# A stack of local-attention layers rebuilt: 32-query blocks, block-diagonal keys and values, queries turned in PSUM, keys turned on GpSimd

## The chip, the cores and the metric

One Trainium2 chip, eight cores on two dies. Each core computes one of the eight sequences (256 tokens of 128 features, float32); there is no traffic between cores. The metric is the device time of the slowest core, in microseconds.

## What is computed

Four levels of "half feed-forward, attention, half feed-forward" around a residual. Level 2's two half steps are each a whole stack of six layers, and this stack is what the change is about. Shortened:

```python
def attn_layer(x, Wqkv, qs, ksc, Wo):            # 16 heads of 64, n = 256
    q, k, v = split(x @ Wqkv)
    q, k = l2norm(q) * qs, l2norm(k) * ksc       # per head
    q = q * cos * scale + rotate_half(q) * sin * scale
    k = k * cos / scale + rotate_half(k) * sin / scale
    # each query sees itself and the 32 keys before it
    attn = softmax(where(mask, -max, 8 * q @ k.T))
    return (attn @ v) @ Wo

for i in range(6):
    x = attn_layer(shift_tokens(x), ...) + x
    x = (a * gelu(gate)) @ W2 + b2 + x           # a, gate = split(layernorm(shift_tokens(x)) @ W1 + b1)
```

`shift_tokens` takes the upper 64 features from the token before.

## The kernel before

`program` runs the levels one after the other; `stage_stack` (L2152) is called twice. A stack is cut into 12 steps: 6 layers times 2 halves of 128 tokens. Every engine gets one hand-written order, a `body(s)` per step, and in it two steps are interleaved: the back part of step `e = s` (attention, output, layer norm, feed-forward) and the front part of step `u = s + 1` (projections, norms, rotation, turning to features on partitions). Body -1 has only a front part, body 11 only a back part, so 11 bodies are full. Front of u needs z of step u - 2 (the same half, one layer earlier), written at the end of the body before. Engines meet through counted semaphores (`att`).

Front part of a step. PE's `project` (L2295) makes q, k, v, each 128 x 1024, in the two-bank PSUM tile `wide`, one after the other; ACT's `copy_raw` copies q and k to SBUF (`raw`, L2491) and squares them (L2498). POOL's `by_cos` (L2629) multiplies by the cosines, DVE's `by_sin` (L2694, two pieces) by the sines with the halves of a head swapped, `sum_turns` (L2703) adds both, `scale` (L2682) multiplies by the reciprocal norm. The norm goes over DVE (`norms`, reduction L2710, clamp L2715), ACT (logarithm and exponential, L2519 and L2521) and POOL (`refine`, four small operations, L2637 to L2643). PE turns q and k (`turn_qk`, L2313) and ACT copies them to `qT` and `kT` (L2512).

Back part. Queries go in blocks of 64, so a block reaches 96 keys. Eight pairs of heads form two teams. `score(step, m)` adds the mask band by a matmul against the identity, then does 16 matmuls of 64 x 64 by 96 or 64 keys (L2334), one for each pair, block and head. DVE's `shift` (L2722 maximum, L2726 subtraction) and ACT's exponential (L2528) follow; DVE's `sum_probs` (L2734, L2736) gives the reciprocal of the sums, and POOL's `normal_probs` (L2648) multiplies the probabilities by it. PE turns them (`turn_probs`, L2350), ACT copies them (L2535), and `weigh` (L2365) multiplies by the windows of v, which SP has gathered by DMA (`windows`, L2267). The context comes out with features on partitions, is copied (`ctxT`, L2543) and goes into `output` (L2390). Then follow the residual `zc` (L2743), a turn to tokens (L2398), statistics, POOL's power for `rstd` (L2654), normalization (L2759), a turn back (L2403), `normed` (L2551), the up matmuls (L2412), gelu (L2566), `gated` (L2766), `down` (L2419) and z (L2777).

`fill` and `fill_turn` (L2375, L2381) are matmuls of the identity whose results nobody reads, 11 to a body.

Ahead of `stage_stack` runs other work; the first stage, `stage_moe` at level 0, starts with a layer norm whose `xn` (L672) waits for POOL's power (L636).

## Time and profile before

Three runs: 1168.33, 1198.46 (the median) and 1263.4 us. The page shows one profiled execution on its slowest core. Its own time stands nowhere but in its span, 1162.0 us; the other cores took 1131.8 to 1141.5 us, and this one had a mean granted clock of 0.860 where they had 0.880 to 0.888.

| | PE | DVE | ACT | POOL |
|---|---|---|---|---|
| busy, us | 957.5 | 693.1 | 520.2 | 317.7 |
| share of the span | 82% | 60% | 45% | 27% |

A row of the timeline gives the start in us, the duration, the engine, the line of the kernel, the operation with output and inputs, and the count of instructions that were merged; in brackets the idle time ahead and what ended it. A float32 matmul is two instructions. "PEld" is the loading of weights, which overlaps with matmuls. Granted clock 1.00 is 2.4 GHz, 0.50 is 1.2 GHz.

### The profile page before, as it was taken

The page shows a single profiled execution, that of the slowest core. Times are in us where ns is not written, and L with a number is a line of the kernel's source. Part 1 is how long each engine was busy: PE and PEld are TensorE (multiplying, and loading weights), DVE is VectorE, ACT ScalarE, POOL GpSimd, SP SyncE. Part 2 cuts the span into 40 slices and gives each one's busy share as a digit, 9 for nine tenths or more (in the row PEclk, how much of TensorE's full clock was granted, in tenths as well). Part 3 has the DMA queues.
Part 4 walks back from the last instruction along what each step waited for, and adds up shares of the span by engine and source line. Part 5 has one row for each costly group of instructions (what it writes and reads, how often), then busy time and mean ns, then how long its engine had stood idle before and what let it go on. Part 6 is the DMA issues. An engine that isn't in the chain of part 4 may idle for free. (4 is left out here: it accounts for less than half of the span.)

```text
span 1162.0 us, 20676 instructions; the slowest of 8 cores (1131.8 to 1162.0 us)
## 1 busy us (share of the span) xinstructions
PE 957.5 (82%) x7984; PEld 720.7 (62%) x7984; DVE 693.1 (60%) x1152; ACT 520.2 (45%) x867; POOL 317.7 (27%) x369
## 2 busy tenths in 40 slices
PE   6898958468888888888799488888888888599988
PEld 5775937246666666666666266666666666485647
DVE  1442232378888888888441578888888888351114
ACT  2412421345655556565422256666655565322212
POOL 0000012234444444444110344444444444101000
PEclk8998979688998889898889689898989888796559
DMA  6060010011313131311150011313131311120000
GB/s 192 15 202 1 1 33 2 0 24 28 116 28 115 28 115 28 115 28 24 28 200 1 0 24 28 115 29 122 36 121 38 114 24 28 42 86 12 0 1 5
DMA packets 24463, 62.45 MB, mean 54 GB/s; under 512 B 5800, under 2 KB 9136, under 8 KB 24368
## 3 DMA queue, kind: packets, MB, share of 16 engines
q1 hardware_dynamic: 24368, 61.14, 17.5%
q8 instruction: 64, 1.05, 0.4%
q14 instruction: 31, 0.25, 0.1%
HBM read 43.70 MB, written 0.13 MB: 38 GB/s over the span
## 5 line engine op out<-in xcount | busy, mean ns | idle before, releaser
L2648 POOL TENSOR_TENSOR stage_probs<-stage_probs,stage_rsum 128x768 f32<-128x768 f32 x48 | 70.6, 1471 | 264.6 <-DVE stage_rsum L2736 264.6
L2682 DVE TENSOR_TENSOR stage_qk<-stage_qk,stage_rnorm 128x1024 f32<-128x1024 f32 x48 | 110.1, 2293 | 20.6 <-POOL stage_rnorm L2643 20.6
L2694 DVE TENSOR_TENSOR stage_halves<-stage_raw,stack_tables 128x512 f32<-128x512 f32 x96 | 110.7, 1191 | 15.0 <-ACT stage_raw L2491 15.0
L2629 POOL TENSOR_TENSOR stage_halves<-stage_raw,stack_tables 128x1024 f32<-128x1024 f32 x48 | 114.2, 2379 | 15.3 <-ACT stage_raw L2491 15.3
L2365 PE MATMUL stage_pv<-stage_probsT,stage_v_win 96*64 96x64 f32 x1536 | 77.2, 266 | 5.7 <-ACT stage_probsT L2535 4.0
L2381 PE MATMUL stage_turn<-ident 128*128 128x128 f32 x468 | 81.1, 293 | 0.0
L2381 PEld LDWEIGHTS stage_turn<-ident 128*128 128x128 f32 x468 | 68.0, 200 | 20.8 <-issue 15.1
L2365 PEld LDWEIGHTS stage_pv<-stage_probsT,stage_v_win 96*64 96x64 f32 x1536 | 66.4, 174 | 21.2 <-ACT stage_probsT L2535 16.9
L2350 PE MATMUL stage_score_psum<-ident,stage_probs 128*96 128x128 f32 x192 | 36.3, 351 | 51.8 <-POOL stage_probs L2648 51.8
L2313 PE MATMUL stage_turn<-ident,stage_qk 128*128 128x128 f32 x384 | 61.1, 283 | 17.2 <-DVE stage_qk L2682 16.5
L2390 PE MATMUL stage_f_psum<-stage_ctxT,stack_wo 128*128 128x128 f32 x384 | 73.5, 369 | 0.0
L2390 PEld LDWEIGHTS stage_f_psum<-stage_ctxT,stack_wo 128*128 128x128 f32 x384 | 68.1, 275 | 2.5
L2512 ACT ACTIVATE stage_qT<-stage_turn 128x512 f32<-128x512 f32 x48 | 28.7, 597 | 90.2 <-PE stage_turn L2313 90.2
L2350 PEld LDWEIGHTS stage_score_psum<-ident,stage_probs 128*96 128x96 f32 x192 | 27.0, 159 | 55.7 <-POOL stage_probs L2648 55.0
L1186 ACT ACTIVATE stage_probs<-stage_ring 128x768 f32<-128x768 f32 (+1 forms) x24 | 21.2, 883 | 88.6 <-PE stage_ring L1050 88.5
L2528 ACT ACTIVATE stage_probs<-stage_shifted 128x768 f32<-128x768 f32 x48 | 40.5, 844 | 43.2 <-DVE stage_shifted L2726 43.2
L2734 DVE TENSOR_REDUCE stage_sums<-stage_probs 128x8 f32<-128x768 f32 x48 | 45.4, 947 | 23.6 <-ACT stage_probs L2528 23.6
L533 PE MATMUL stage_h_psum<-stage_xT,experts_w_up 128*128 128x256 f32 x192 | 55.2, 416 | 4.4 <-DMA experts_w_down<-in_L_w_down 3.7
L2703 DVE TENSOR_TENSOR stage_qk<-stage_halves 128x1024 f32<-128x1024 f32 x48 | 58.3, 1214 | 0.0
L2313 PEld LDWEIGHTS stage_turn<-ident,stage_qk 128*128 128x128 f32 x384 | 45.3, 146 | 19.3 <-DVE stage_qk L2682 17.7
L2710 DVE TENSOR_REDUCE stage_norm<-stage_square 128x16 f32<-128x1024 f32 x48 | 57.3, 1193 | 0.0
L2722 DVE TENSOR_REDUCE stage_negmax<-stage_score_psum 128x8 f32<-128x768 f32 x48 | 45.1, 939 | 16.7 <-PE stage_score_psum L2334 16.7
(318 smaller groups left out, 2024.3 us busy)
## 6 DMA issues: line engine op xcount, KB each, us to landing
stage_v_win<-stage_v SPq DMA_DIRECT2D x36, 256.0 KB, 3.5
stack_wq<-in_T_wq SPq DMA_DIRECT2D x12, 512.0 KB, 5.4
stack_wk<-in_T_wk SPq DMA_DIRECT2D x12, 512.0 KB, 6.5
stack_wv<-in_T_wv SPq DMA_DIRECT2D x12, 512.0 KB, 7.0
stack_wo<-in_T_wo SPq DMA_DIRECT2D x12, 512.0 KB, 8.0
stage_v_win<-stage_v SPq DMA_DIRECT2D x12, 384.0 KB, 4.0
stack_w<-in_T_w SPq DMA_DIRECT2D x12, 341.0 KB, 7.1
stage_v_win<-stage_v SPq DMA_DIRECT2D x24, 128.0 KB, 2.9
```

The source lines that it names most:

```text
L533: ins = nc.tensor.matmul(h_psum[n % banks][:, :], w_up[:, e, c * P:(c + 1) * P], xT[:, step % 2, :], start=True, stop=True)
L2313: ins = nc.tensor.transpose(turn[:, j * P:(j + 1) * P], qk[:, chunk, pair * P:(pair + 1) * P], chip.ident[:, :])
L2350: ins = nc.tensor.transpose(turned_probs(n)[0:REACH, 2 * j + h, :], probs[:, n // 2, h, (n % 2) * 2 + j, :], chip.ident[:, :])
L2365: ins = nc.tensor.matmul(pv_psum[h * LD:(h + 1) * LD, at:at + QBLOCK], v_win[:, layer_of(step) % 2, block, 2 * (2 * n + j) + h, :], probsT ...
L2381: nc.tensor.matmul(turn[:, (n % 4) * P:(n % 4 + 1) * P], chip.ident[:, :], chip.ident[:, :], start=True, stop=True)
L2390: ins = nc.tensor.matmul(out_psum, weight("wo", step)[:, c, :], ctxT[:, c, :], start=c == 0, stop=c == LPAIRS - 1, skip_group_check=True)
L2629: nc.gpsimd.tensor_tensor(to, heads, cos, ALU.mult).then_inc(att["by_cos"], 1)
L2648: nc.gpsimd.tensor_tensor(probs[:, m], probs[:, m], rsum[:, m].to_broadcast([P, 2, GROUPED, REACH]), ALU.mult)\
L2682: nc.vector.tensor_tensor(heads, heads, rnorm[:, n, :].rearrange("p (h o) -> p h o", o=1).to_broadcast([P, LH, LD]), ALU.mult).then_inc(at ...
L2694: ins = nc.vector.tensor_tensor(out[:, :, to], heads[:, :, source], sin[:, :, to].to_broadcast([P, LH, LD // 2]), ALU.mult)
L2703: nc.vector.tensor_tensor(qk[:, n, :], halves[:, n, 0, :], halves[:, n, 1, :], ALU.add).then_inc(att["turn_sum"], 1)
L2710: nc.vector.tensor_reduce(norm2[:, n, :], square[:, n, :].rearrange("p (h d) -> p h d", d=LD), AX.X, ALU.add)\
```

## The change

Both stacks are rewritten on every engine; nothing outside them changes but two `memset` instructions in the first stage.

- **Blocks of 32 queries**, which reach 64 keys. The two heads of a pair are done in one matmul: `kT` holds each head's keys in its own 64 partitions and zeros in the others, so 128 partitions by (2 heads x 64 keys) give both heads' scores. A team is still 16 matmuls, now with 32 queries stationary and 128 columns moving. The same holds for `v_win`, whose two heads stand block-diagonally in 128 partitions. The zeros are written once, by POOL, in the first stage (`clear`).
- **Values by DMA**: 8 transfers for the first half of a layer, 10 for the second, where it was 3.
- **Probabilities** are 512 columns a team instead of 768, are turned in 4 transposes a team instead of 8 and not multiplied by the reciprocal sums. The context comes out with tokens on partitions; DVE's `normal_context` multiplies it by the reciprocals and PE turns it (8 transposes).
- **Order of projections**: k, q, v instead of q, k, v, q in PSUM banks of its own.
- **q** isn't copied to SBUF. ACT squares it from PSUM; DVE multiplies by sines from PSUM to SBUF, by cosines in place in PSUM, adds in PSUM and scales to SBUF. PE turns it back into the same banks.
- **k** is copied to SBUF; sines, sum and scaling run on POOL beside the cosines, and so do both clamps.
- **The fill matmuls** are gone, and so is the `memset` at the start of each stack.

```diff
@@ -642,6 +642,8 @@
+            if angles:
+                chip.stack.clear(pool)
...
-QBLOCK = 64
+QBLOCK = 32
...
@@ -2290,133 +2306,137 @@
...
+                for i in range(GROUPED):
+                    for b in range(BLOCKS):
+                        first = t * P + b * QBLOCK
+                        seen = slice(max(first - WINDOW, 0), first + QBLOCK)
...
+                                               qT[:, GROUPED * m + i, block_of(b)], kT[:, GROUPED * m + i, :, seen],
...
+                for j in range(GROUPED):
+                    for b in range(BLOCKS):
+                        ins = nc.tensor.matmul(tiles4(context_psum[:, :])[block_of(b), j, :], probsT[:, m, j, block_of(b)],
+                                               v_win[:, half_of(step), b, :, GROUPED * m + j, :], start=True, stop=True, skip_group_check=True)
...
@@ -2619,34 +2621,53 @@
...
+            def sin_of_k(step):
+
+                heads, out = by_head(raw_k[:, :]), by_head(sin_k[:, :])
...
+                    ins = nc.gpsimd.tensor_tensor(out[:, :, into], heads[:, :, source], sin[:, :, into].to_broadcast([P, LH, LD // 2]), ALU.mult)
...
+            def scale_k(step):
+
+                pool.wait_ge(*att("rnorm", step, NTH["k"] + 1))
...
+                nc.gpsimd.tensor_tensor(by_head(rows_k[:, :]), by_head(sum_k[:, :]), by, ALU.mult).then_inc(att["rows_k"], 1)
...
@@ -2656,84 +2677,86 @@
...
+            def cos_of_q(step):
+
+                dve.wait_ge(*att("by_sin", step, 1))
...
+                nc.vector.tensor_tensor(by_head(flat(q_psum)), by_head(flat(q_psum)), cos, ALU.mult).then_inc(att["turned_q"], 1)
...
+            def normal_context(step, m):
+
+                dve.wait_ge(*att("pv", step, m + 1))
+                dve.wait_ge(*att("rsum", step, m + 1))
+                nc.vector.tensor_tensor(context[:, m], by_head(context_psum[:, :]), rsum[:, m].to_broadcast([P, GROUPED * 2, LD]), ALU.mult)\
+                  .then_inc(att["normal"], 1)
```

POOL in one full body, before. `stage_refined` and `stage_rnorm` are the refinement of the reciprocal norm (of k of step e first, then of q of step u), `stage_halves` the cosine product.

```order
L2637 TENSOR_TENSOR stage_refined<-stage_clamped,stage_root 128x16
L2639 TENSOR_TENSOR stage_refined<-stage_refined,stage_root 128x16
L2641 TENSOR_SCALAR stage_refined<-stage_refined 128x16
L2643 TENSOR_TENSOR stage_rnorm<-stage_refined,stage_root 128x16
L2648 TENSOR_TENSOR stage_probs<-stage_probs,stage_rsum 128x768
L2629 TENSOR_TENSOR stage_halves<-stage_raw,stack_tables 128x1024
L2648 TENSOR_TENSOR stage_probs<-stage_probs,stage_rsum 128x768
```

POOL in one full body of the change, up to the power for the layer norm (`stage_rstd`).

```order
L2629 TENSOR_TENSOR stage_cos_k<-stage_raw_k,stack_tables 128x1024
L2637 TENSOR_TENSOR stage_sin_k<-stage_raw_k,stack_tables 128x16x32 x2
L2657 TENSOR_SCALAR stage_clamped_k<-stage_norm_k 128x16
L2644 TENSOR_TENSOR stage_sum_k<-stage_cos_k,stage_sin_k 128x1024
L2664 TENSOR_TENSOR stage_refined_k<-stage_clamped_k,stage_root_k 128x16
L2666 TENSOR_TENSOR stage_refined_k<-stage_refined_k,stage_root_k 128x16
L2668 TENSOR_SCALAR stage_refined_k<-stage_refined_k 128x16
L2670 TENSOR_TENSOR stage_rnorm_k<-stage_refined_k,stage_root_k 128x16
L2657 TENSOR_SCALAR stage_clamped_q<-stage_norm_q 128x16
L2652 TENSOR_TENSOR stage_rows_k<-stage_sum_k,stage_rnorm_k 128x1024
L2675 TENSOR_TENSOR stage_rstd<-stage_var,minus_half 128x1
```

The whole rotation of k now stands on POOL ahead of the power.

ACT in the change, from the layer norm's scaling (`stage_fxnT`) to the first exponential of the next body:

```order
L2556 ACTIVATE stage_fxnT<-stage_context_psum,stack_cols 128x128
L2534 ACTIVATE stack_kT<-stage_turn 64x4x128 x2
L2572 ACTIVATE stage_gelu<-stage_team_psum,stack_cols 128x128 x2
L2572 ACTIVATE stage_gelu<-stage_team_psum,stack_cols 85x128
L2520 ACTIVATE stage_v<-stage_kv_psum 128x1024
L2534 ACTIVATE stack_kT<-stage_turn 64x4x128 x2
L2526 ACTIVATE stage_qT<-stage_q_psum 128x512 x2
L2565 ACT_TABLE_LOAD
L2539 ACTIVATE stage_probs<-stage_shifted 128x512
```

Before, one copy of q stood between `stage_fxnT` and `stage_v`, and one copy of k behind the gelus ahead of the table load, with the last copy of k behind it:

```order
L2551 ACTIVATE stage_fxnT<-stage_f_psum,stack_cols 128x128
L2512 ACTIVATE stage_qT<-stage_turn 128x4x128
L2505 ACTIVATE stage_v<-stage_wide 128x1024
L2566 ACTIVATE stage_gelu<-stage_f_psum,stack_cols 128x128 x2
L2566 ACTIVATE stage_gelu<-stage_f_psum,stack_cols 85x128
L2512 ACTIVATE stage_kT<-stage_turn 128x4x128
L2560 ACT_TABLE_LOAD
L2512 ACTIVATE stage_kT<-stage_turn 128x4x128
L2528 ACTIVATE stage_probs<-stage_shifted 128x768
```

All six copies of turned q and k now stand between the layer norm and the next scores.

## Rows read from the trace of the kernel before

**Rows 1.** Stretches, core 0: us; busy PE, PEld, DVE, ACT, POOL; granted clock; DMA

```profile
216.00:246.00 30.00, 14.64 (x46) 8.54 (x46) 16.90 (x19) 9.46 (x18) 11.35 (x15) 0.66 0.00 0
331.43:359.64 28.21, 24.71 (x236) 19.12 (x234) 23.14 (x32) 16.65 (x28) 11.72 (x13) 0.88 0.12 30
```

**Rows 2.** Instructions by line (ns min/median/max, first to last start); then timeline

```profile
L2212 POOL MEMSET stage_zc<- x2: 102/102/103, 217.6 to 644.1; 128x2 f32 x2
L2785 DVE SCALAR_TENSOR_TENSOR x_all<-stage_wide,x_all x2: 423/424/425, 583.8 to 1009.2; 128x256 f32<-128x256 f32 x2
...
247.98 0.96 DVE L2722 TENSOR_REDUCE stage_negmax<-stage_score_psum 128x8 f32<-128x768 f32 x1 [3.56 <-PE stage_score_psum L2334]
...
557.33 0.96 DVE L2722 TENSOR_REDUCE stage_negmax<-stage_score_psum 128x8 f32<-128x768 f32 x1 [0.44 <-PE stage_score_psum L2334]
```

**Rows 3.** Timeline of one body: start, us, engine, line, operation [idle before <-releaser]

```profile
333.23 1.88 PE L2303 MATMUL stage_wide<-stack_wq,stage_z 128*128 128x512 f32 x4
...
335.37 0.89 PE L2334 MATMUL stage_score_psum<-stage_kT,stage_qT 64*64 64x96 f32 x32
...
338.16 2.36 POOL L2629 TENSOR_TENSOR stage_halves<-stage_raw,stack_tables 128x1024 f32<-128x1024 f32 x1
...
338.40 3.27 DVE L2694 TENSOR_TENSOR stage_halves<-stage_raw,stack_tables 128x512 f32<-128x512 f32 x2
...
342.85 1.47 POOL L2648 TENSOR_TENSOR stage_probs<-stage_probs,stage_rsum 128x768 f32<-128x768 f32 x1 [2.33 <-DVE stage_rsum L2736]
...
344.37 1.08 PE L2350 MATMUL stage_score_psum<-ident,stage_probs 128*96 128x128 f32 x8 [2.34 <-POOL stage_probs L2648]
```

**Rows 4.** Stretches, PE only: us, busy, granted clock, DMA

```profile
342.10:344.40 2.30, 0.03 (x1) 1.00 0.00 0
347.80:351.40 3.60, 3.60 (x19) 0.50 0.00 0
```

**Rows 5.** Instructions by line, DVE

```profile
L2694 DVE TENSOR_TENSOR stage_halves<-stage_raw,stack_tables x96: 677/701/2839, 228.8 to 969.0; 128x512 f32<-128x512 f32 x96
L2682 DVE TENSOR_TENSOR stage_qk<-stage_qk,stage_rnorm x48: 1224/2284/3372, 236.4 to 979.1; 128x1024 f32<-128x1024 f32 x48
L2726 DVE TENSOR_TENSOR stage_shifted<-stage_score_psum,stage_negmax x48: 956/957/958, 249.0 to 988.6; 128x768 f32<-128x768 f32 x48
```

**Rows 6.** Groups by line and form, POOL: xcount, busy us, mean ns, idle

```profile
L2641 POOL TENSOR_SCALAR stage_refined<-stage_refined 128x16 f32<-128x16 f32 x48 | 36.3, 757 | 4.2
...
L2654 POOL TENSOR_TENSOR stage_rstd<-stage_var,minus_half 128x1 f32<-128x1 f32 x24 | 13.1, 544 | 107.2 <-DVE stage_var L2753 107.2
```

**Rows 7.** Timeline of the first attention stage, PE

```profile
94.53 0.86 PE L1070 MATMUL stage_pvT<-stage_probs,stage_v 128*32 128x256 f32 x16
```

**Rows 8.** Groups by line and form, PE: fill matmuls on turn

```profile
L2381 PE MATMUL stage_turn<-ident 128*128 128x128 f32 x468 | 81.1, 293 | 0.0
```

**Rows 9.** Groups by line and form, ACT

```profile
L2491 ACT ACTIVATE stage_raw<-stage_wide 128x1024 f32<-128x1024 f32 x48 | 48.5, 1010 | 11.6 <-PE stage_wide L2303 11.6
...
L2512 ACT ACTIVATE stage_qT<-stage_turn 128x512 f32<-128x512 f32 x48 | 28.7, 597 | 90.2 <-PE stage_turn L2313 90.2
```

**Rows 10.** Instructions by line, entry of a stack; then timeline of the start

```profile
L2216 POOL MEMSET stage_v_win<- x2: 1794/1794/1795, 219.4 to 645.9; 32x2048 f32 x2
L2249 DVE TENSOR_SCALAR stage_tokens<-x_all,stage_norm_moments,stage_norm_rstd x4: 1601/1698/1796, 219.5 to 646.3; 128x128 f32<-128x128 f32 x4
...
8.09 0.60 DVE L672 TENSOR_SCALAR stage_xn<-x_all,stage_norm_moments,stage_norm_rstd 128x128 f32<-128x128 f32 x2 [0.81 <-POOL stage_norm_rstd L636]
...
12.35 0.44 PE L498 MATMUL stage_turn<-ident,stage_xn 128*128 128x128 f32 x2 [0.86 <-DMA experts_beta<-in_L_beta]
...
18.88 6.63 PE L533 MATMUL stage_h_psum<-stage_xT,experts_w_up 128*128 128x256 f32 x16 [1.35 <-DMA experts_w_down<-in_L_w_down]
```

**Rows 11.** Timeline, SP; then the page's DMA issues (KB, us to landing)

```profile
328.96 1.83 SPq L2267 DMA_DIRECT2D stage_v_win<-stage_v  x3
...
stage_v_win<-stage_v SPq DMA_DIRECT2D x36, 256.0 KB, 3.5
```

More of the change, by code:

```diff
@@ L99, in __init__ @@
         self.loop = Signals(nc, ctx, "loop", seeded=True, **dict.fromkeys(loop_names, 0))
-        self.once = Signals(nc, ctx, "once", **dict.fromkeys(["loaded", "fixed", "set", "reduced", "chain", "tables", "entered", "angled", "left"] + [f"experts{n}" for n in range(LOADS)], 0))
+        self.once = Signals(nc, ctx, "once", **dict.fromkeys(["loaded", "fixed", "set", "reduced", "chain", "tables", "entered", "angled", "left", "cleared"] + [f"experts{n}" for n in range(LOADS)], 0))
         self.layer = Signals(nc, ctx, "layer", **STACK_LAYER)
@@ L2110 @@
     TABLE_LOADS = 64
+    CLEARED = 2
     def __init__(self, chip, ctx):
@@ L2215, in _ @@
                   .then_inc(att["rstd"], 1)
-                nc.gpsimd.memset(v_win[0:WINDOW, :, 0, :, :], 0.0).then_inc(once["set"], 1)
                 pool.wait_ge(*once("set", 1))
@@ L2292, in _ @@
         def _(pe):
-            def project(step, n):
-                if n == 0:
-                    pe.wait_ge(*att("z", step, 2))
-                    pe.wait_ge(*att("v", step))
-                else:
-                    pe.wait_ge(*att("raw", step, n))
-                name = ("wq", "wk", "wv")[n]
-                pe.wait_ge(*ready(name, step))
-                for c in range(2):
-                    ins = nc.tensor.matmul(wide[:, c, :], z[:, here(step)], weight(name, step)[:, c * 512:(c + 1) * 512], start=True, stop=True)
-                ins.then_inc(att["proj"], 1)
@@ L2371, in fill @@
-            def fill(s, done, ahead, count):
-                pe.wait_ge(*att("probsT", max(s, 0), done * runs(s) + ahead * runs(s + 1)))
-                for n in range(count):
-                    nc.tensor.matmul(flip[:, (n % 4) * P:(n % 4 + 1) * P], chip.ident[:, :], chip.ident[:, :], start=True, stop=True)
-            def fill_turn(s, done, ahead, count):
-                pe.wait_ge(*att("qkT", max(s, 0), done * runs(s) + ahead * runs(s + 1)))
-                for n in range(count):
-                    nc.tensor.matmul(turn[:, (n % 4) * P:(n % 4 + 1) * P], chip.ident[:, :], chip.ident[:, :], start=True, stop=True)
@@ L2383, in output, with project, project_k @@
-            def output(step, j):
-                pe.wait_ge(*att("ctxT", step, j + 1))
-                if j == 0:
-                    pe.wait_ge(*att("z", step, 4))
+            def project(step, bank, n):
+                pe.wait_ge(*ready("w" + n, step))
+                for c in range(2):
+                    ins = nc.tensor.matmul(bank[:, c, :], z[:, here(step)], weight("w" + n, step)[:, c * 512:(c + 1) * 512], start=True, stop=True)
+                ins.then_inc(att["proj"], 1)
+            def project_k(step):
+                pe.wait_ge(*att("z", step, 2))
+                pe.wait_ge(*att("v", step))
+                project(step, kv_psum, "k")
@@ new lines, in turn_context, with output @@
+            def turn_context(step, m):
+                pe.wait_ge(*att("normal", step, m + 1))
+                for j in range(GROUPED):
+                    ins = nc.tensor.transpose(team_psum[:, m, j * P:(j + 1) * P],
+                                              context[:, m, 2 * j:2 * j + 2, :].rearrange("p h d -> p (h d)"), chip.ident[:, :])
+                ins.then_inc(att["ctxT_psum"], 1)
+            def output(step, m):
+                pe.wait_ge(*att("ctxT", step, m + 1))
+                if m == 0:
@@ new lines, in copy_qT, with copy_kT @@
+            def copy_qT(step, m):
+                act.wait_ge(*att("qT_psum", step, m + 1))
+                act.wait_ge(*att("scores", step, m + 1 - TEAMS) if step else att("scores", step))
+                nc.scalar.activation(qT[:, pairs_of(m), :], tiles4(q_psum[:, m, :]), ACT.Copy).then_inc(att["qT"], 1)
+            def copy_kT(step, m):
+                act.wait_ge(*att("kT_psum", step, m + 1))
+                act.wait_ge(*att("scores", step, m + 1 - TEAMS) if step else att("scores", step))
+                for h in range(2):
+                    lane = slice(h * LD, (h + 1) * LD)
+                    nc.scalar.activation(kT[lane, pairs_of(m), h, here(step)], tiles4(turn[:, :])[lane], ACT.Copy).then_inc(att["kT"], 1)
@@ L2545, in normed, with copy_ctxT @@
+            def copy_ctxT(step, m):
+                act.wait_ge(*att("ctxT_psum", step, m + 1))
+                nc.scalar.activation(ctxT[:, pairs_of(m), :], tiles4(team_psum[:, m, :]), ACT.Copy).then_inc(att["ctxT"], 1)
             def normed(step):
@@ new lines, in sin_of_k @@
+            def sin_of_k(step):
+                heads, out = by_head(raw_k[:, :]), by_head(sin_k[:, :])
+                sin = tables[:, layer_of(step), 3, half_of(step):half_of(step) + 1, :]
+                for half in range(2):
+                    into, source = (slice(0, LD // 2), slice(LD // 2, LD))[::1 if half == 0 else -1]
+                    ins = nc.gpsimd.tensor_tensor(out[:, :, into], heads[:, :, source], sin[:, :, into].to_broadcast([P, LH, LD // 2]), ALU.mult)
+                ins.then_inc(att["turned_k"], 1)
```

546 lines of the change are left out of this document (259 added, 287 removed).

## The prediction

> **What bounds the kernel now.** I read the busy shares by stretch first. Then the ends of the two stacks: 217.6 to 584.2 us, and 644.1 to 1009.6 us, together 732 of 1162 us [rows 2]; nearly all of the change is in them. In one body PE is busy 24.7 of 28.2 us and DVE 23.1, ACT 16.7, POOL 11.7 [rows 1]: no engine is full, so the body is set by a chain. Its length comes from the first `negmax` reduction of the first body and that of the last one in stack one: (557.33 - 247.98)/11 = 28.12 us a body. Ahead of them stand 30.4 us of entry and first front half, behind them 26.9 us of last body and exit [rows 2].
>
> The chain is in the timeline of one body [rows 3]. PE projects q (1.88 us), then scores team 1 (335.37). DVE shifts it and at 338.40 starts the sine products of q, which take 3.27 us for the pair; only behind them can it sum the probabilities of team 1. POOL multiplies them by the reciprocal (342.85, 1.47 us), and PE, empty since 342.1, turns them at 344.37. This gap is followed by half clock: granted 0.50 (the 1.2 GHz level) from 347.8 to 351.4, after 2.30 us with 0.03 us of work [rows 4]. Sixteen output matmul instructions fall into it.
>
> Two of DVE's rows are long for another reason. The sine product is 677 ns at its shortest and 2839 at its longest; the scaling by the norm is 1224 at its shortest, 2284 in the median and 3372 at its longest [rows 5]. The long sine pair lies beside POOL's cosine product (338.16, 2.36 us) [rows 3]. The shift, which reads PSUM and a small SBUF operand, is 956 to 958 ns in all 48 cases [rows 5]. So DVE waits for POOL when both its big inputs lie in SBUF: 3.27 - 2 x 0.68 = 1.9 on the sines, and twice 2.28 - 1.22 on the scalings, together 4.0 us a body. The Trainium skill ("SBUF — State Buffer", Who interferes with whom) says that a DVE instruction with two SBUF inputs contends with a GpSimd instruction that reads SBUF, and that whoever starts first keeps the shared port. These rows agree.
>
> **The change, part by part, for one body.** t = 0 is the end of team 0's scores.
>
> DVE. Rotation of k leaves (two sine halves, a sum, a scaling); both clamps leave; q reads PSUM. What is left, from [rows 5] by element count (512 elements 0.68, 1024 about 1.21): two shifts 2 x 1.37, two sums with reciprocals 2 x 0.88, two norms 2.4, two context scalings 2 x 0.68, q's sines 1.36, cosines, sum and scaling 3.6, and some 3.6 of the unchanged small ones: 16.8 us instead of 23.1. For q with one operand in PSUM and one in SBUF the trace has no row of this size. Below: no wait for POOL, as the shift. Above: the waits stay, +4. I take the lower end, since the shift is the nearest row.
>
> POOL. It loses two multiplications of probabilities (2 x 1.47) and q's cosine product, and gains k's sines, sum and scaling and both clamps. One 1024-element product is 2.36 [rows 3]. Two sine halves: 2.36 (strided chunks of 32; above, 3.8 if they keep DVE's ratio of worst to best). Sum 2.36, scaling between 1.96 (768 elements in 1.47 us, by element) and 2.36; I take 2.36. A clamp or a correction is 757 ns in the mean [rows 6] but those are slowed by the same port; 0.22 where nothing disturbs, which I take, since DVE no longer reads two big SBUF operands. Sum: 4 x 2.36 + 2 clamps 0.4 + 8 small ones 1.8 + power 0.54 + gaps 1.1 = 13.3 us, up from 11.7, and now in a row.
>
> PE. Per team 16 matmuls (32 instructions) of 32 rows by 128 columns, for scores and for weighing, against 16 of 64 by 96 before (0.89 us, [rows 3]). The nearest row is the attention stage's: 16 instructions of form 128*32 with 256 columns in 0.86 us [rows 7], 54 ns each; at half the columns 27 ns, so 32 take 0.87 to 1.1 us; above, 1.7 at no gain from fewer columns. I take 1.1 and 0.25 for the mask. The Trainium skill ("TensorEngine Tiling (Array Packing)", Tiling Modes) gives four independent tiles at 128x32, and says that a change of tiling mode drains the engine. The row above shows neither a drain nor a loss beside its neighbours. Turned probabilities fall from 16 to 8, 8 context turns come, and all fill matmuls go (468 instructions of 293 ns in the mean on `turn` alone, [rows 8]); they fill waiting time only. PE's work is near 18.3 us at full clock: projections 5.6, scores 2.7, 32 turns 3.4, weighing 2.2, outputs 1.8, up and down 2.0, two small turns 0.6 (turns and outputs from the 1.08 us of 8 turns [rows 3]).
>
> ACT. Copies of 512 elements are 0.597, of 1024 1.01 [rows 9]. It loses one 1024 copy (q) and two probability copies; k's copies become four half-partition ones (2.4 us instead of 1.2; same free size, so same time). Sum about 16.5, unchanged.
>
> **The new chain.** k projected, copied by ACT: 3.15. POOL: cosines 5.6, sines 8.0, clamp 8.3, sum 10.7, refinement 11.9, clamp 12.2, scaling 14.6, then the power for the layer norm 15.2. That power is queued behind the scaling of k; DVE's variance is ready at about 13.9 by the other route (q projected 5.3, weighing 6.4, team 1 weighed 8.6, contexts turned 10.0, output 11.8, sum 12.7, statistics 13.9), so it waits 0.7 us, and normalize, ACT's fxnT and the gate wait behind it. Then normalize 15.7, turn 16.05, fxnT 16.6, k's copies 17.8, gelus 18.65, v 19.7, k's second copies 20.9, q's first copy 21.5, scores of the next team 0 22.9. The z of this step is ready at about 20.7, ahead of that. So 22.9 us a body with full clock.
>
> Clock. PE now idles 0.8 us at 6.8, 0.8 at 12, 0.8 at 14.6 and 1.6 at 19.8, none as long as the 2.3 us of [rows 4], but the fills are gone. I take one fall per body as now; on the path lie then one score pass and one group of up matmuls, 1.3 us more: 24.2.
>
> Sum over 22 full bodies: 22 x (28.12 - 24.2) = 86. Last bodies, where no front half competes: about 22.5 plus exit instead of 26.9, twice 4. Entry: the two token operations take 1698 ns each beside a `memset` of 1794, where the same operation in the start's normalization takes 0.60 for a pair [rows 10]; the `memset` is gone, and I take twice 2 for entry and first front half, of which 1.2 is this wait and the rest DVE's waits for POOL. Together 98. Against it stand the two new memsets in the first MoE stage: 12288 elements a partition at 1794/2048 ns = 10.8 us on POOL right behind the power, beside the normalization (8.09 in this trace). As the tokens wait for their `memset`, so would it, and the transposes, at 12.35 us now, would come at 19.2; 3.3 us later the expert matmuls could start, at 22.5 rather than 18.88: 3.6 us lost, between 0 and 3.6. Net -94.
>
> The profiled execution has a span of 1162.0, and the fastest shown run is 1168.3, so some 6 us lie around the span: 1068 + 6 = 1074. The median shown, 1198.5, is 2.6% above the fastest; from it the same saving gives 1104. I predict 1085, 11 above the lower, since a median can hold a disturbed run; the rivals below get the same 17 us over their span.
>
> **Rivals.** (a) No fall of the clock: 22.9 a body, 29 us less: 1056. For it: no gap of 2.3 us. Against: the fills held PE busy, and are gone.
> (b) The windows of values. They go out as 8 or 10 transfers a step rather than 3, and three take 1.82 us to issue [rows 11], 0.6 each: ten 6 us from 19.7, and landed some 3.5 us later (the same rows), 29.2. Weighing of the next body wants them at 22.9 + 5.3 = 28.2. One us late against 0.7 of slack; with slower POOL products and q's waits kept the body is 26.5 and the time 1135.
> (c) Slower than before: without fills PE stays at half clock. The first front half, where PE worked 14.6 of 30 us, had 0.66 granted [rows 1]. On the two routes, 0.7 us apart, lie 12.3 us of PE work (projections 3.5, scores 2.6, turns 2.6, weighing 2.2, outputs 0.9, up 0.5). All of it at half clock: 22.9 + 12.3 - 0.7 = 34.5 a body, 22 x 6.4 = 141 slower, less 8 at the ends: 1312. It decides from 5.2/12.3 = 42% of that work at half clock.
> (d) The POOL chain merely replaces the old one: sines at 3.8, small ops at 0.5 as now, a late window: 28 a body, and only the ends gain: 1168, no change against the fastest run shown.
> [...]
>
> **How the numbers follow.** Forecast 0.42, (a) 0.25, (b) 0.18, (c) 0.07, (d) 0.08. 2% is about what a measurement of this kernel can tell. Faster 0.85, same 0.07, slower 0.08. The range goes from (a), with the lighter k scaling, at 1040, to (b) with a slowish median, 1150; it leaves out (c) and (d).
>
> **What would show it.** In the trace after: `negmax` starts of team 0 about 24 us apart; DVE's q products at 1.2 us whatever POOL does; POOL's four big operations near 2.36 and busy some 13 us a body; `rstd` waiting behind `rows_k`; weighing released by ACT, not by a DMA; mean granted clock of a body near 0.9. The prediction falls if the sines on POOL cost much over 1.2 us each, if q's rows in PSUM are slow, or if the granted clock falls under 0.8.

## The result and the profile after

The changed kernel took 1010.1 us (1009.7 to 1012.6 in three executions), the kernel before 1168.3 and 1168.6 beside it: a ratio of 0.864, 95% interval 0.860 to 0.868, 13.6% less. The prediction was 1085, range 1040 to 1150: right in sign, far too small in size. The profiled execution has a span of 1010.7 us and took 1012.6.

Part of this is not the change. Windows of the last stage, kernel before, core 0 (the core of the page) and then core 3 (start and end in us, length; busy PE, PEld, DVE, ACT, POOL with instructions; granted clock; DMA):

```profile
1009.60:1162.00 152.40, 131.48 (x644) 94.87 (x644) 47.14 (x141) 35.66 (x61) 7.54 (x7) 0.70 0.09 28
...
1010.00:1131.80 121.80, 101.79 (x644) 78.57 (x644) 47.35 (x141) 35.62 (x61) 7.53 (x7) 0.91 0.11 34
```

The same 644 matmul instructions take 131.5 us at 0.70 and 101.8 at 0.91. In many executions of either kernel some cores run this stage so, the slowest core is then 25 to 30 us later, and the experiments below are told by executions without such a core. Those of before took 1143.0 to 1145.6. Measured against them, the change itself is worth about 134 us; some 25 of the 158 belong to this stage, which the change does not touch.

The page after, core 4: busy time, against 957.5, 693.1, 520.2 and 317.7 us before on PE, DVE, ACT and POOL, and the group of `weigh`:

```profile
PE 812.0 (80%) x7364; PEld 584.4 (58%) x7364; DVE 528.4 (52%) x1080; ACT 486.5 (48%) x841; POOL 323.7 (32%) x441
...
L2389 PE MATMUL stage_context_psum<-stack_v_win,stage_probsT 128*32 128x128 f32 x1536 | 55.3, 288 | 24.0 <-ACT stage_probsT L2544 16.5
```

Windows after, core 4: entry and first front half, the 11 full bodies, last body with exit, then one full body. The first and the last answer to [rows 1].

```profile
220.79:249.69 28.90, 14.44 (x64) 8.06 (x64) 8.73 (x14) 10.67 (x19) 11.87 (x18) 0.62 0.07 18
249.69:495.18 245.49, 209.81 (x2311) 143.00 (x2311) 176.30 (x308) 170.29 (x286) 128.68 (x176) 1.00 0.32 88
495.18:522.63 27.45, 17.74 (x151) 13.71 (x150) 8.98 (x22) 7.35 (x14) 0.55 (x1) 0.64 0.11 29
317.00:339.24 22.24, 19.12 (x215) 13.07 (x212) 16.01 (x28) 15.61 (x27) 11.70 (x16) 1.00 0.22 54
```

249.69 and 495.18 are the starts of the first and the last `negmax` of team 0, as in [rows 2]. A full body takes (495.18 - 249.69)/11 = 22.32 us instead of 28.12. Most bodies take 22.14; the longest, 22.9, waits for the windows of v (below, rival (b)). Granted clock is 0.99 or 1.00 in every full body of both stacks, where one body of before had 0.88. Entry with first front half is 28.9 us (30.4 before); last body and exit, up to the start of the stack's last operation, 27.4 (26.5 before). So the full bodies give 22 x 5.8 = 128 us, and the ends 2 x (1.5 - 0.9) = 1.

One full body after, timeline (start, us, engine, line), the chain that the prediction followed:

```profile
320.17 2.36 POOL L2629 TENSOR_TENSOR stage_cos_k<-stage_raw_k,stack_tables 128x1024 f32<-128x1024 f32 x1 [9.53 <-ACT stage_raw_k L2498]
...
322.49 2.51 POOL L2637 TENSOR_TENSOR stage_sin_k<-stage_raw_k,stack_tables 128x512 f32<-128x512 f32 x2
...
325.37 2.37 POOL L2644 TENSOR_TENSOR stage_sum_k<-stage_cos_k,stage_sin_k 128x1024 f32<-128x1024 f32 x1
...
329.17 1.90 POOL L2652 TENSOR_TENSOR stage_rows_k<-stage_sum_k,stage_rnorm_k 128x1024 f32<-128x1024 f32 x1
...
330.92 0.15 DVE L2776 TENSOR_SCALAR stage_var<-stage_moments 128x1 f32<-128x1 f32 x1
...
331.15 0.55 POOL L2675 TENSOR_TENSOR stage_rstd<-stage_var,minus_half 128x1 f32<-128x1 f32 x1
...
332.57 0.46 ACT L2556 ACTIVATE stage_fxnT<-stage_context_psum,stack_cols 128x128 f32<-128x128 f32 x1 [1.69 <-PE stage_context_psum L2420]
...
335.00 1.02 ACT L2520 ACTIVATE stage_v<-stage_kv_psum 128x1024 f32<-128x1024 f32 x1
...
337.13 1.09 ACT L2526 ACTIVATE stage_qT<-stage_q_psum 128x512 f32<-128x512 f32 x2
...
338.11 1.08 PE L2366 MATMUL stage_team_psum<-stack_kT,stage_qT 128*32 128x64 f32 x32
```

The next cosine product starts at 342.31, so the period here is 342.31 - 320.17 = 22.14 us. POOL works in one row from 320.17 to 331.07. The variance is ready at the same moment (330.92 + 0.15), and the power follows at 331.15. Behind it ACT works almost without a pause until `qT` ends at 338.22; then come the scores, the projection of k, its copy, and POOL again. DVE's sine pair of q takes 1.28 us and the cosines 1.23 while POOL is in its sum or behind it.

### The profile page after: what moved, and what is told of

It reads as the page before. It is cut to its first block and busy times, and to the rows that moved or that the text cites. A ratio compares the mean times of both kernels' runs of the same rounds, so it can differ in the third digit from the quotient of the medians.

```text
span 1010.6 us, 19145 instructions; the slowest of 8 cores (999.2 to 1010.7 us)
## 1 busy us (share of the span) xinstructions
PE 810.9 (80%) x7364; PEld 583.7 (58%) x7364; DVE 528.4 (52%) x1080; ACT 486.8 (48%) x841; POOL 323.8 (32%) x441
## 5 line engine op out<-in xcount | busy, mean ns | idle before, releaser
L2629 POOL TENSOR_TENSOR stage_cos_k<-stage_raw_k,stack_tables 128x1024 f32<-128x1024 f32 x24 | 56.7, 2360 | 227.2 <-ACT stage_raw_k L2498 227.2
L2389 PE MATMUL stage_context_psum<-stack_v_win,stage_probsT 128*32 128x128 f32 x1536 | 54.4, 284 | 24.8 <-ACT stage_probsT L2544 16.5
L2637 POOL TENSOR_TENSOR stage_sin_k<-stage_raw_k,stack_tables 128x512 f32<-128x512 f32 x48 | 60.0, 1271 | 0.0
L2534 ACT ACTIVATE stack_kT<-stage_turn 64x512 f32<-64x512 f32 x96 | 56.7, 591 | 6.9 <-PE stage_turn L2348 5.7
L2644 POOL TENSOR_TENSOR stage_sum_k<-stage_cos_k,stage_sin_k 128x1024 f32<-128x1024 f32 x24 | 56.7, 2363 | 1.9
L2313 PE MATMUL stage_kv_psum<-stack_wk,stage_z 128*128 128x512 f32 x96 | 51.4, 661 | 3.8 <-PEq L2213 3.8
L2366 PE MATMUL stage_team_psum<-stack_kT,stage_qT 128*32 128x128 f32 (+1 forms) x1536 | 53.6, 274 | 0.0
L2407 PE MATMUL stage_team_psum<-stage_ctxT,stack_wo 128*128 128x128 f32 x384 | 50.4, 286 | 0.0
L546 PEld LDWEIGHTS stage_o_psum<-experts_w_down,stage_hidden 128*128 128x128 f32 x384 | 47.3, 192 | 1.8 <-DVE stage_hidden L739 0.5
L546 PE MATMUL stage_o_psum<-experts_w_down,stage_hidden 128*128 128x128 f32 x384 | 47.9, 275 | 0.1
L2348 PE MATMUL stage_turn<-ident,stage_rows_k 128*128 128x128 f32 x192 | 30.9, 286 | 19.7 <-POOL stage_rows_k L2652 17.1
L2758 DVE TENSOR_TENSOR stage_context<-stage_context_psum,stage_rsum 128x512 f32<-128x512 f32 x48 | 33.2, 691 | 22.8 <-PE stage_context_psum L2389 22.7
```

The lines of the kernel that those rows point to most:

```text
L546: ins = nc.tensor.matmul(o_psum[e % 2][:, t, :], hidden[:, e % 2, c, t * P:(t + 1) * P], w_down[:, e, c, :], start=c == 0, stop=c == chunk ...
L2313: ins = nc.tensor.matmul(bank[:, c, :], z[:, here(step)], weight("w" + n, step)[:, c * 512:(c + 1) * 512], start=True, stop=True)
L2366: ins = nc.tensor.matmul(scores(m)[block_of(b), 2 * i:2 * i + 2, REACH - (seen.stop - seen.start):REACH], qT[:, GROUPED * m + i, block_of( ...
L2389: ins = nc.tensor.matmul(tiles4(context_psum[:, :])[block_of(b), j, :], probsT[:, m, j, block_of(b)], v_win[:, half_of(step), b, :, GROUPE ...
L2407: ins = nc.tensor.matmul(out_psum, weight("wo", step)[:, c, :], ctxT[:, c, :], start=c == 0, stop=c == LPAIRS - 1, skip_group_check=True)
L2534: nc.scalar.activation(kT[lane, pairs_of(m), h, here(step)], tiles4(turn[:, :])[lane], ACT.Copy).then_inc(att["kT"], 1)
```

## The experiments

All are the whole program on eight cores. The body is read as above, from the first to the last `negmax` of team 0 in the first stack. A time given without a range is that of one execution.

**Before without its fills.** The calls of `fill` and `fill_turn` in the stack are gone.

```diff
-                fill_turn(s, 4, 0, 3)
```

> The kernel before without its 11 fill matmuls a body in both stacks. My forecast's step: the fills were not what set the clock in the kernel before, one fall a body stays with or without them, so 28.1 us a body stays within 0.5 and the time within 1% of before. Rival (the fills hold the clock): PE's gaps around the projections grow, the granted clock of a body falls from 0.88 to 0.75 or less, a body takes 30 us or more, the time is 40 us or more above before (ratio 1.03 or more).

1146.8 and 1147.3 us, against 1143.0 of before; body 28.16 us, granted clock 0.88 for 0.90. Windows of its full bodies, then those of before (core 3):

```profile
254.95:564.71 309.76, 245.81 (x2333) 171.45 (x2334) 254.94 (x341) 184.57 (x297) 128.93 (x143) 0.88 0.22 62
...
248.90:558.09 309.19, 266.92 (x2575) 201.60 (x2576) 254.77 (x341) 184.85 (x297) 128.92 (x143) 0.90 0.22 62
```

21 us of PE work less in 11 bodies, 0.02 of clock less, and the same length, so my forecast's step held. Two single bodies of before (core 3) say the same of the clock:

```profile
389.73:417.79 28.06, 24.74 (x235) 18.74 (x236) 23.16 (x32) 16.85 (x27) 11.72 (x13) 0.88 0.12 31
445.86:473.92 28.06, 23.38 (x235) 17.56 (x236) 23.16 (x32) 16.74 (x27) 11.73 (x13) 0.94 0.13 33
```

Neither the fills nor the second fall of the clock were on the path of a full body of before. The last body became 1.2 us longer.

**Before without the multiplication of the probabilities.**

```diff
-                nc.gpsimd.tensor_tensor(probs[:, m], probs[:, m], rsum[:, m].to_broadcast(...), ALU.mult)
+                nc.gpsimd.tensor_tensor(rsum[:, m], rsum[:, m], rsum[:, m], ALU.mult)
-                pe.wait_ge(*att("normal", step, n // 2 + 1))
+                pe.wait_ge(*att("probs", step, n // 2 + 1))
```

This kernel leaves out the normalization of the attention. ACT's exponential also waits for the sums of the team before, which read the same tile.

> The kernel before with POOL's multiplication of the probabilities by the reciprocal sums left out (the probabilities go unnormalized to the output; the two 1.47 us products a body become two tiny ones that nobody on PE waits for). Theory 1 (the gap of PE before the turned probabilities brings the half clock): the 2.3 us gap goes, the granted clock of a body rises from 0.88 to 0.97 or more, and a body takes 24.5 to 25.5 us instead of 28.1: 57 to 80 us less. Theory 2 (the clock does not hang on that gap): the clock stays at 0.86 to 0.90 and a body loses only part of the 2.3 + 1.5 us, 26 to 27 us: 25 to 45 us less. Theory 3 (DVE's waits for POOL set the pace, since the sine products beside the cosine product stay): 27.5 us or more.

1125.7 us; body 27.15. All full bodies, then one in which the clock fell and the next one:

```profile
255.09:553.77 298.68, 248.46 (x2575) 180.83 (x2576) 238.18 (x341) 183.08 (x297) 101.46 (x143) 0.97 0.22 64
417.26:446.19 28.93, 24.49 (x235) 17.84 (x236) 21.65 (x31) 16.67 (x27) 9.22 (x13) 0.88 0.38 114
446.19:472.75 26.56, 22.01 (x235) 16.11 (x236) 21.66 (x32) 16.63 (x27) 9.23 (x13) 1.00 0.12 31
```

The mean hides two kinds of body. Where the clock stays at 1.00 a body takes 26.5 to 26.9 us, 1.2 to 1.6 less than before; where it falls, 27.7 to 29.0. In the first of the two bodies shown the half clock lies on the projection of v (3.62 us for 1.89), and it costs 2.4 us, where in before 0.88 and 0.94 gave the same length. No theory holds as it was put: the clock came back to 0.97, as theory 1 wanted, but even at full clock the body is over a microsecond longer than the 25.5 that it allowed, and it is under the 27.5 of theory 3. What is left at full clock is a body of 26.6 us with DVE busy for 21.7 of it. That DVE and its exchange with POOL set this pace is the reading that is left, and the next runs test it in the changed kernel.

**After with q through SBUF.** ACT copies q, and DVE reads it and writes the rotated q in SBUF.

```diff
+                if n == "q":
+                    nc.scalar.activation(raw_q[:, :], source, ACT.Copy)
-                heads, out = by_head(flat(q_psum)), by_head(sin_q[:, :])
+                heads, out = by_head(raw_q[:, :]), by_head(sin_q[:, :])
```

> The changed kernel with q copied to SBUF by ACT (1.0 us more on ACT a body), and DVE's sines, cosines, sum and scaling of q done from SBUF to SBUF; PE still turns q into the PSUM banks. Theory 1 (with both inputs in SBUF, DVE waits for POOL): the sine pair and the cosine product, which lie beside POOL's sum of k, grow from 1.28 and 1.23 us to 2 to 3.3 us each or as a pair, DVE's busy time in a body grows from 16.0 by 2 us or more, and a body takes 23.5 to 25 us instead of 22.3 (26 to 60 us more). Theory 2 (PSUM or SBUF makes no difference to DVE): the four rows stay at 1.2 to 1.3 us, and only ACT's copy can be felt: 22.3 to 22.8 us a body, at most 11 us more.

1045.2 us; body 23.74. DVE's sines and cosines of q here (ns min/median/max), then the same two of the changed kernel; full bodies; one body's timeline:

```profile
L2709 DVE TENSOR_TENSOR stage_sin_q<-stage_raw_q,stack_tables x48: 679/711/1531, 235.4 to 879.6; 128x512 f32<-128x512 f32 x48
...
L2716 DVE TENSOR_TENSOR stage_turned<-stage_raw_q,stack_tables x24: 1224/1226/3246, 237.4 to 880.3; 128x1024 f32<-128x1024 f32 x24
...
L2706 DVE TENSOR_TENSOR stage_sin_q<-stage_q_psum,stack_tables x48: 678/680/682, 234.1 to 844.4; 128x512 f32<-128x512 f32 x48
...
L2713 DVE TENSOR_TENSOR stage_q_psum<-stage_q_psum,stack_tables x24: 1231/1232/1233, 235.4 to 845.1; 128x1024 f32<-128x1024 f32 x24
```

```profile
252.01:513.20 261.19, 210.24 (x2311) 142.61 (x2311) 183.92 (x308) 179.33 (x297) 156.61 (x176) 1.00 0.29 83
```

```profile
331.51 2.36 POOL L2647 TENSOR_TENSOR stage_sum_k<-stage_cos_k,stage_sin_k 128x1024 f32<-128x1024 f32 x1
...
332.90 2.14 DVE L2709 TENSOR_TENSOR stage_sin_q<-stage_raw_q,stack_tables 128x512 f32<-128x512 f32 x2
...
335.08 1.22 DVE L2716 TENSOR_TENSOR stage_turned<-stage_raw_q,stack_tables 128x1024 f32<-128x1024 f32 x1
...
335.22 1.15 POOL L2671 TENSOR_SCALAR stage_refined_k<-stage_refined_k 128x16 f32<-128x16 f32 x1
```

Read from PSUM, no sine product took over 682 ns and no cosine product over 1233; from SBUF they go up to 1531 and 3246. DVE waits at 332.90 for POOL's sum, and then POOL waits for DVE: its small operations, 0.20 to 0.22 us in the changed kernel, take 0.55 to 1.15. POOL's busy time in the full bodies is 156.6 us instead of 128.7, that of DVE 183.9 instead of 176.3. Theory 1 holds for the body, but DVE's busy time grew by 0.7 us a body where I had 2 or more; most of the waiting is on POOL's side, where the row to `rows_k` stands. How much of the 1.4 us is ACT's new copy (ACT is busy 179.3 us instead of 170.3) was not separated. The Trainium skill ("SBUF — State Buffer", Who interferes with whom) says that the order of issue decides which of the two blocks; here both are blocked in turn, and these rows agree.

**After with k's rotation back on DVE.** `sin_of_k`, `sum_of_k` and `scale_k` move from `nc.gpsimd` to `nc.vector`.

```diff
-                    ins = nc.gpsimd.tensor_tensor(out[:, :, into], heads[:, :, source], ...)
+                    ins = nc.vector.tensor_tensor(out[:, :, into], heads[:, :, source], ...)
```

> The changed kernel with the sines, the sum and the scaling of k put back on DVE (SBUF to SBUF), POOL keeping the cosines, the clamps and the refinement. POOL's row from raw_k to rows_k, 10.9 us, is cut; DVE's busy time in a body grows from 16.0 by 3.8 us of work. Theory 1 (DVE and POOL block each other where both read large SBUF operands): the sine pair of k, beside the cosine product, takes about 3.3 us instead of 1.4, POOL's small operations grow from 0.22 to 0.5 us and more, DVE is busy 21 us or more a body, and a body takes 23.5 to 25.5 us (26 to 70 us more than the changed kernel). Theory 2 (the length of POOL's row sets the body, wherever its work goes): rows_k is ready earlier, and a body takes 22 us or less, the time 1010 or less.

1101.8 us, against 1007.1 of the changed kernel on the same chip; body 26.45 (core 1).

```profile
249.95:540.89 290.94, 221.13 (x2311) 152.39 (x2311) 222.53 (x352) 169.63 (x286) 55.10 (x132) 0.95 0.25 73
```

This is the dearest of the parts that were tried, 4.1 us a body, and above the range of theory 1. DVE is busy 20.2 us a body, POOL 5.0. The sine pair takes 2.3 us in the mean for the 3.3 that I put down, and POOL's small operations stayed at 0.20 to 0.30 us in the mean. So the waits for each other came out smaller than forecast, and DVE's own queue is the likelier share; the run does not separate them. Bodies at full clock take 25.9 us, those with a fall up to 27.3. The order on DVE was not tuned for this. The Trainium skill ("Perfetto Trace Analysis", Optimizing Scalar/DVE Operations) warns that moving work between GpSimd and DVE might not help, since they share a read port. Here it helped, by 4.1 us a body. What stayed on DVE beside POOL reads PSUM; whether the move pays without that was not run.

**After with fills.** 11 fill matmuls a body on `turn`, at about the old places.

> The changed kernel with 11 fill matmuls a body put back on the bank that turned keys use, at the places of before. Full bodies ran at a granted clock of 1.00 without them. Theory 1 (a dense PE holds the clock by itself): full bodies stay at 22.3 +-0.3 us, the time at 1.00 to 1.01 of the changed kernel; only the last bodies of the stacks (granted 0.64) can gain, 2 to 4 us in all. Rival (fills take PE time on the path): 0.3 us or more a body, 7 us or more above the changed kernel.

1043.9 us (1042.7 to 1044.9); body 24.13. Full bodies and last body:

```profile
250.87:516.33 265.46, 234.01 (x2553) 173.12 (x2554) 176.79 (x308) 169.10 (x286) 128.75 (x176) 1.00 0.29 81
516.33:539.10 22.77, 15.52 (x173) 12.34 (x173) 8.98 (x21) 7.35 (x14) 0.55 (x1) 0.90 0.13 35
```

The rival was right, and by more than it said: the clock was 1.00 already, and the fills, which stand among others ahead of the projections and of `weigh`, cost 1.8 us a body. The last body, though, came down from 27.4 to 22.8 us, more than I gave it.

**After with the sines of k done twice.**

> The changed kernel with POOL's two sine products of k done twice (the second time into a spare tile), 2.5 us more on POOL a body. If POOL's row is on the path from body to body, as my chain has it: 24.8 us a body at full clock, 22 x 2.5 = 55 us more than the changed kernel (ratio to before near 0.91). If the longer gap that this opens on PE (from 0.7 to 2.5 us or more ahead of the turns) also brings a fall of the clock: 1.3 us or more a body on top, 85 us or more in all, and the granted clock of a body near 0.9. If POOL has slack (the back part of the step sets the pace): less than 1 us a body, under 22 us.

1070.6 us (1068.5 to 1073.1 in four); body 24.99, 2.67 more for 2.5 us of POOL work. Again there are two kinds of body. At full clock they take 24.5 us, 2.3 more than the 22.14 above, so POOL's row is on the path. In 7 of the 22 the clock fell to 0.87, and they take 26.2, so a fall costs 1.7 us here. One of each, then their output matmuls (`output`), each behind a gap of 1.45 us:

```profile
326.31:352.50 26.19, 21.88 (x211) 14.75 (x212) 16.01 (x28) 15.27 (x27) 14.14 (x18) 0.87 0.18 45
352.50:376.97 24.47, 19.23 (x211) 12.99 (x212) 16.02 (x29) 15.30 (x27) 14.11 (x18) 1.00 0.45 145
```

```profile
337.98 3.23 PE L2408 MATMUL stage_team_psum<-stage_ctxT,stack_wo 128*128 128x128 f32 x16 [1.45 <-ACT stage_ctxT L2550]
...
364.18 2.05 PE L2408 MATMUL stage_team_psum<-stage_ctxT,stack_wo 128*128 128x128 f32 x16 [1.45 <-ACT stage_ctxT L2550]
```

```profile
337.98:341.20 3.22, 3.22 (x16) 0.60 0.00 0
...
337.79:342.00 4.21, 4.21 (x67) 1.00 0.69 172
```

Sixteen output instructions take 3.23 us in the first body and 2.05 in the second, behind the same gap. So the length of this gap does not tell by itself whether the clock falls. The last row is the changed kernel, behind its longest gap in that body, 1.14 us: full clock.

**After with fills at the ends only**: 60 instructions behind the first projections, some 60 in the last body.

> The changed kernel with fill matmuls only where the full bodies aren't: about 30 behind the first step's projections, while PE waits 8.5 us for POOL, and about 35 in the gaps of the last body, which ran at a granted clock of 0.64; none in the 11 full bodies. With fills everywhere the last body came to 22.8 us instead of 27.4. If the half clock is what the ends lost: last body 22.8 us or less, first front (28.9 us, clock 0.62) 2 to 3.5 us shorter, full bodies at 22.3 as before, in all 13 to 17 us less than the changed kernel (about 995). Rival (the late windows of values set the last body, and fills add to it): 0 to 5 us less.

1002.6 us in one execution; body 22.39, last body 23.0, entry with first front 27.4. Last body of this kernel (the changed kernel's is above, at 0.64):

```profile
496.00:519.00 23.00, 18.06 (x211) 15.53 (x210) 8.95 (x21) 7.34 (x14) 0.55 (x1) 1.00 0.16 41
```

With fills and full clock the last body is 4.4 us shorter. The first front half gained 1.5 us for the 2 to 3.5 forecast, and the whole 7.5 for 13 to 17, from one execution. The rival's wait is there too (ahead of the first `weigh` PE waits for the windows of v, 1.8 us with fills and 2.2 without), but it stays where it was.

**After in another order.** The power ahead of k's scaling on POOL; on ACT v right behind `fxnT` and the second half of `kT` last; on PE the up matmuls ahead of the turns of k (not in the cut below).

```diff
 POOL: cos_of_k sin_of_k clamp(k) sum_of_k
-refine(k) clamp(q) scale_k deviation refine(q)
+clamp(q) refine(k) refine(q) deviation scale_k
 ACT, from normed:
-copy_kT(0) gate copy_v copy_kT(1) copy_qT(0) copy_qT(1)
+copy_v gate copy_kT(0) copy_qT(0) copy_qT(1) copy_kT(1)
```

> The changed kernel with other orders on three engines: POOL does the power of the layer norm and the refinement of q ahead of the scaling of k; ACT copies v right behind the scaling of the layer norm, then gelu, then the first half of kT and the queries, then the second half; PE does the up matmuls ahead of the turns of k and the down matmuls ahead of the second. Theory 1 (the row from the power to the scores sets the body, 1.5 us from rows_k's end to fxnT and 5.6 us of ACT behind it): about 1.0 to 1.3 us less a body, 20.9 to 21.4 us, 20 to 29 us less than the changed kernel. Theory 2 (POOL's row from raw_k to rows_k, 10.9 us, is all that counts, and here it ends 1.7 us later): 22.3 us or more, no gain or a loss up to 35 us.

985.0 us (981.6 to 988.4 in three); body 21.39: the size of theory 1, at the lower edge of its gain.

```profile
326.06 0.55 POOL L2671 TENSOR_TENSOR stage_rstd<-stage_var,minus_half 128x1 f32<-128x1 f32 x1 [0.56 <-DVE stage_var L2772]
...
326.58 1.90 POOL L2648 TENSOR_TENSOR stage_rows_k<-stage_sum_k,stage_rnorm_k 128x1024 f32<-128x1024 f32 x1
...
327.84 1.01 ACT L2518 ACTIVATE stage_v<-stage_kv_psum 128x1024 f32<-128x1024 f32 x1
...
332.26 1.20 ACT L2532 ACTIVATE stack_kT<-stage_turn 64x512 f32<-64x512 f32 x2
```

The power is not what gave it. In the changed kernel the variance and k's scaling are ready together, and in both kernels the power starts 14.0 us behind the `negmax` of team 0. k's scaling ends 2.5 us later here (16.5 us behind it for 14.0) and the body is shorter all the same, which speaks against theory 2. By the rows, what became shorter is ACT's row from `fxnT` to the end of `qT`, 4.9 us for 5.65: the second copies of `kT`, 1.20 us, now run beside the scores (332.26). Undisturbed bodies went from 22.14 to 21.39 by this, 0.75; the other 0.18 of the mean is nearly all the late windows of v, which no full body of the first stack waits for here, as v is copied earlier. The three new orders were not run one by one.

**After with the memsets later** (POOL waits for the routing weights first).

> The changed kernel with the two memsets of the first stage put behind the routing weights instead of right behind the first power. If they cost what I put them at by blocking DVE's two xn operations (10.4 us in the changed kernel's trace against 0.60): the first expert matmuls start near 19 us instead of 23.7, and the time falls by 3 to 4.5 us, if nothing behind them is blocked instead. Rival (they block a later DVE operation as long): within 1 us of the changed kernel.

1010.3 to 1010.5 us in three executions: no gain. Start of the changed kernel, then of this one:

```profile
8.00 3.51 POOL L2130 MEMSET stack_kT<- 128x4096 f32 x1
...
8.09 10.43 DVE L674 TENSOR_SCALAR stage_xn<-x_all,stage_norm_moments,stage_norm_rstd 128x128 f32<-128x128 f32 x2 [0.81 <-POOL stage_norm_rstd L636]
...
23.86 4.20 PE L533 MATMUL stage_h_psum<-stage_xT,experts_w_up 128*128 128x256 f32 x16
...
31.29 0.42 DVE L237 TENSOR_TENSOR angle_sum<-angle_parts 128x256 f32<-128x256 f32 x1 [5.36 <-DMA angle_parts<-in_L_ffn_phi_noise]
```

```profile
8.09 0.60 DVE L675 TENSOR_SCALAR stage_xn<-x_all,stage_norm_moments,stage_norm_rstd 128x128 f32<-128x128 f32 x2 [0.81 <-POOL stage_norm_rstd L636]
...
19.84 5.20 PE L533 MATMUL stage_h_psum<-stage_xT,experts_w_up 128*128 128x256 f32 x16 [4.41 <-DMA experts_w_down<-in_L_w_down]
...
30.37 0.42 DVE L237 TENSOR_TENSOR angle_sum<-angle_parts 128x256 f32<-128x256 f32 x1 [12.18 <-DMA angle_parts<-in_L_ffn_phi_noise]
```

The mechanism is as I had it: 10.43 us for the two `xn` beside the memsets, 0.60 without, and expert matmuls 4.0 us earlier. But DVE's `angle_sum` waits for a DMA until 30 to 31 us either way, and the mixing of the experts is queued behind it. The loss is covered.

**Order and fills together, and the changed kernel once more.**

> The orders of after_order together with fills in the last body and behind the first step's projections. If both gains are independent: full bodies 21.4 us, last body 22.5 to 23 us instead of 26.3, first front 27.4 us, in all 974 to 977. If fills spoil the new order: above 980.

> The changed kernel once more, unchanged, on the chip of the two runs beside it: 1010 +-3, full bodies at 22.3 us. It ties the two to the same chip.

979.1 against 1007.1 us, one execution of each on the same chip: 2.8% less, and 2 us above the 974 to 977 forecast. The full bodies are 21.38 us at clock 1.00 and the last body 21.4, so there the fills' gain was kept; in the repeat of the changed kernel they are 22.29.

```profile
247.56:482.72 235.16, 208.48 (x2310) 142.55 (x2310) 176.13 (x308) 167.10 (x285) 128.65 (x176) 1.00 0.34 91
482.72:504.10 21.38, 18.13 (x211) 15.60 (x211) 8.97 (x21) 8.42 (x15) 0.55 (x1) 1.00 0.10 25
```

## Why the prediction missed

**What bounds the kernel.** Half right. That no engine was full and that DVE and POOL wait for each other held: q through SBUF cost 1.4 us a body, k on DVE 4.1. The gap and half clock of [rows 3, 4], which stood first in my reading of the chain, were worth 1.2 to 1.6 us together (bodies at full clock of before without the multiplication), and the fills nothing. The parts tried in the changed kernel do not add up: 1.4, 4.1 and 1.8 for the fills are 7.3 of a gain of 5.8.

**Engine sums.** DVE 16.0 us for 16.8, POOL 11.7 for 13.3, of which 1.1 was gaps (sines 2.51 for 2.36, k's scaling 1.90 for 2.36, each small operation 0.20 to 0.22 as taken), PE 19.1 for 18.3, ACT 15.6 for 16.5. Scores take 1.08 us for 1.1. The lower end for q from PSUM was right.

**The new chain.** With t = 0 at the end of team 0's scores (317.05), POOL's sum ends at 10.7 (forecast 10.7), k's scaling at 14.0 (14.6), the variance is ready at 14.0 (13.9), `fxnT` ends at 16.0 (16.6), v's copy at 19.0 (19.7), the next scores at 22.1 (22.9). One mis-sized term is k's scaling, 0.5 us. One wait was not there: I let the power stand 0.7 us behind that scaling, and it stood behind it for none, since both it and the variance were ready at 14.0. The rest is small terms behind them.

**The step that failed is the clock:** "I take one fall per body as now", 1.3 us. There was none in the 22 full bodies, whose granted clock is 0.99 to 1.00. The runs show a gap of 1.14 us followed by full clock, one of 2.2 us in the last body by half clock, and gaps of 1.45 us by the one or the other. I had PE's gaps at 0.8 to 1.6 and drew the fall from the missing fills, which held nothing in before; the forecast had no row for it. What decides over a fall stays open. This was rival (a), 22.9 us a body. Body 22.32 instead of 24.2 makes 41 us of the miss, 29 by the clock and 13 by the chain. A fall, where one came, cost more than my 1.3 us: 1.7 with the sines done twice.

**The ends.** Forecast twice 4 and twice 2 us, measured twice -0.9 and twice 1.5. Here the fall that I had put in the full bodies happened, at a clock of 0.64: the last body alone leaves PE waiting. At full clock it is 23.0 us, near the 22.5 plus exit that I had. The forecast of 12 us for the ends was 11 too much.

**The start.** Forecast 3.6 us lost, between 0 and 3.6; measured 0 as far as it can be told: the first stack starts at 220.5 to 221.9 us on the eight cores, before at 217.6 to 226.3. The blocked `xn` was right, its cover (the DMA of the angles) not seen.

**The sum.** 86 + 12 - 4 = 94 became 128 + 1 - 0 = 129. From 1143 to 1145.6 that leads to 1014 to 1017, and 1010 was measured; some 5 us stay unassigned, within the 10 us by which cores of one execution differ. The last 25 us of the printed ratio are the last stage of core 0. I had its clock before me (0.860 where others had 0.880 to 0.888, 1162 where they had 1132 to 1142) and took the number as the kernel's own. The 6 us around the span were part of the same error: after it is 1.9. So the miss of 75 us is 29 of clock, 13 of chain, some 24 of last stage, 4 of start, 11 that I put on top for a disturbed median, and 5 unassigned, less the 11 of the ends. Even without the fall the forecast was 1056, outside what was measured; the clock is the largest step that failed, the last stage the second.

**Rivals.** (b) came in small part. `weigh` waits mostly for ACT's `probsT` (16.5 of the 24.0 us that PE idles ahead of it). Behind the other 7.5 are the windows of v. They are late by 2.2 us in each last body, and in some full bodies by up to 0.7, as here (the ten transfers, then the `weigh` that starts 1.9 us behind the last issue):

```profile
402.62 7.46 SPq L2268 DMA_DIRECT2D stack_v_win<-stage_v  x10
...
411.94 1.08 PE L2389 MATMUL stage_context_psum<-stack_v_win,stage_probsT 128*32 128x128 f32 x32 [0.73 <-issue]
```

That is some 3 us over the 22 full bodies. (c) needed half clock in 42% of PE's work, and there was none. (d) needed slow POOL operations; two large operands in SBUF on DVE bring them back, as q through SBUF shows. The shares for "same" and "slower" were put the wrong way round: (d), with no change, had 0.08 and (c), slower, 0.07.

Not tried: what brings the low clock of single cores in the last stage, and how much the 32-query blocks and the fewer turns give by themselves.

## What to carry to other kernels

Before a share of half clock is priced, look whether PE's work is on the path there: 0.06 of clock cost nothing in the full bodies of before, 0.12 cost 2.4 us in a body once the multiplication was left out, and some 4 us in one last body of after. Look at single bodies, since a mean can hide two kinds. Let DVE's large products read one operand from PSUM while POOL streams from SBUF; here it was worth 1.4 us a body. Before an operation is blamed for its place in a queue, look whether what it waits for is ready any earlier: the power was not. Fills that were free in one order cost 1.8 us a body in the next; keep them where PE truly idles, at the ends. And compare the stages of all cores before the slowest core's span is taken as the kernel's.

## What the runs showed of the hardware

POOL is held up beside DVE as DVE is beside POOL: a 128x16 operation of 0.20 us took 1.15 beside DVE's cosine product from SBUF (335.08 and 335.22, q through SBUF). POOL multiplies 1024 elements in 2.36 us, but in 1.90 where one operand is a per-head scalar broadcast along the row. Two memsets of 3.51 and 6.92 us, which only write, held a pair of DVE's `tensor_scalar`, with one large SBUF input and two of one element, for their whole length: 10.43 us, where the pair takes 0.60 alone. The 16 score matmuls of 32 queries by 128 columns (64 for the first block of the sequence) start at 338.11 and the projection behind them at 339.12: 63 ns each, and the trace lists no idle time of PE between the two.
